# A recurrent block with routed experts: two 128x512 operations move from GpSimd to VectorE, the small roots change engine, and all four instruction lists are written in a new order

## The chip, the cores and the metric

One core of one Trainium2 chip runs the whole program. The metric is the device time of one execution in microseconds; lower is better. Five engines work side by side, each through its own list of instructions, strictly in that list's order, and they meet at semaphores: TensorE (PE; its weight loads are shown apart as PEld), VectorE (DVE), ScalarE (ACT), GpSimd (POOL) and SyncE (SP), which issues most DMAs.

## The reference

The input x has 32 sequences of 256 tokens with 128 channels, 8192 tokens in all, in fp32. Its normalized form goes through a recurrent block (`s`) and through a layer of one shared and eight routed experts (`g`), and the result is `x + s * silu(g)`.

```python
xn = layernorm(x)
# recurrent block
h = ln(xn);  hx = shift(h)                  # shift: the token before, zero at the start
xk, xv, xr = (h*m + hx*(1-m) for m in (tmk, tmv, tmr))
k, v, sr = xk @ kw.T, xv @ vw.T, sigmoid(xr @ rw.T)
# scan over the tokens of a sequence, with running maximum p and decay w
out = (e1*aa + e2*v) / (e1*bb + e2)         # numerator and denominator of a decayed softmax
x1 = xn + (sr * out) @ ow.T
h = ln(x1);  hx = shift(h)
kk = square(relu((mix of h, hx) @ f_kw.T))  # 512 wide
s = x1 + sigmoid((mix of h, hx) @ f_rw.T) * (kk @ f_vw.T)
# experts
g = shared_swiglu(xn) + swiglu of the one expert with the highest logit, on xn * sigmoid(logit)
return x + s * silu(g)
```

## The kernel before

The tokens are cut into 16 chunks of 512 tokens (two sequences, four tiles of 128 tokens). A chunk of the recurrent block is worked on with channels on the partitions and tokens along the free dimension, so that a tile is 128x512. The kernel has three stretches. In the front every chunk is normalized (`first_stats`, `first`, `first_xn`), transposed, routed (`logits`, `expert_choice`, `expert_rows`), its shared expert is begun, and GpSimd scatters the tokens, 128 rows a piece, into DRAM sorted by expert (`scatter_rows`, 64 pieces, L1613). In the middle 71 expert tiles are loaded, scaled by GpSimd (`scale_rows`, L1620), multiplied on PE (`expert_slot`) and scattered back by GpSimd (`expert_rows_out`, L1625). At the end the routed part is read back, added, gated and stored. The recurrent block of the 16 chunks is woven through all three stretches.

The order of the instructions on each engine is written out by hand: after the functions of an engine's block stands a list of calls such as `state_b(4)`, one per step and chunk, 387 to 472 calls on PE, VectorE and ScalarE. No engine looks ahead of an instruction that waits.

The steps of one chunk of the recurrent block, in the order of the data, with the engine: `make_z1` (VectorE, L2049), `z1_transpose` (PE), `make_h1` (ScalarE, L954), **`make_d1` (GpSimd, L1590)**, the difference `D1` of `h` and its shift, `time_mixes` (VectorE, L2057, three mixes), `key`, `value`, `receptance` (PE), `running_max` and `differences` (VectorE), `decays` (ScalarE, three Exp), `weighted_values`, `state_b`, `state_a`, `present_value`, `den_and_num` (VectorE), `make_tn` (VectorE, L2115), `inverse_of_den` (ScalarE, Ln and Exp), **`make_rw` (GpSimd, L1606)**, the product of the numerator and the inverse, `attention_out` (PE, L398), `make_x2` (VectorE, sum and statistics), `rstd_of_x2` (GpSimd, L1599, a power of -0.5 on 128x4 values), `bias_of_x2` (VectorE, L2140), `make_z2`, `z2_transpose`, `make_h2`, `channel_mixes` (VectorE, the difference at L2148 and two mixes at L2151), the wide layer (`ffn_key`, `ffn_relu`, `ffn_square`, `ffn_value`) and `make_s` (VectorE, L2159 and L2162). `second_rstd` makes the roots of a second normalization, in three parts: chunk 0 on GpSimd, chunks 1 to 3 and chunks 4 to 15 on ScalarE as an Ln and an Exp. ScalarE's functions need table loads, written into its list by hand.

```python
def make_d1(c):
    pool.wait_ge(s_h1, c + 1)
    if c > 0:
        pool.wait_ge(s_mix, 3 * c)
    nc.gpsimd.tensor_tensor(batches(D1[:, :]), now(H1), before(H1), ALU.subtract).then_inc(s_d1, 1)
def make_rw(c):
    pool.wait_ge(s_tn, c + 1)
    pool.wait_ge(s_iq, c + 1)
    if c > 0:
        pool.wait_ge(s_att, c)
    nc.gpsimd.tensor_tensor(RW[:, :], NUM, LQ[:, :], ALU.mult).then_inc(s_rw, 1)
```

Of the kernel before, what the change touches and what calls it, by code (L numbers as in the profile page):

```python
# [48 lines left out]
def program(nc, x, vecs, cst, att_w, f_kw, f_vw, gate_w, sh_up, sh_dn, ex_w, out):  # L49
# [7 lines left out]
    with ctx:  # L57
# [134 lines left out]
        def vec(n):  # L192
            return VEC[:, n:n + 1]
# [143 lines left out]
        def _(pe):  # L337
            def first_transpose(c):
                pe.wait_ge(s_xn, c + 1)
# [6 lines left out]
            def logits(c):  # L346
                pe.wait_ge(s_xt, c + 1)
# [24 lines left out]
            def key(c):  # L372
                pe.wait_ge(s_mix, 3 * c + 1)
# [17 lines left out]
            def attention_out(c):  # L391
                pe.wait_ge(s_rw, c + 1)
# [20 lines left out]
            def ffn_key(c, q):  # L413
                if q == 0:
# [21 lines left out]
            def shared_down(m):  # L436
                pe.wait_ge(s_hs, 2 * m + 2)
# [19 lines left out]
            def shared_part(m, q):  # L457
                if q == 0:
# [60 lines left out]
            pe.wait_ge(s_w, 16 * 2)  # L519
            first_transpose(0)  # L520
            z1_transpose(0)
            pe.wait_ge(s_wu, 16)
            shared_part(0, 0)
            first_transpose(1)
            pe.wait_ge(s_wc, 16 * 2)
            logits(0)
            shared_part(0, 1)
            pe.wait_ge(s_wd, 16)
            shared_part(1, 0)
            first_transpose(2)  # L530
            logits(1)
            pe.wait_ge(s_wa, 16)
            key(0)
            first_transpose(3)
            logits(2)
            logits(3)
            receptance(0)
            first_transpose(4)
            shared_part(1, 1)
            logits(4)  # L540
            first_transpose(5)
            shared_part(2, 0)
            logits(5)
            first_transpose(6)
            routing_prefix(0)
            value(0)
            logits(6)
            shared_part(2, 1)
            first_transpose(7)
            logits(7)  # L550
            shared_part(3, 0)
            first_transpose(8)
            z1_transpose(1)
            shared_part(3, 1)
            first_transpose(9)
            logits(8)
            shared_part(4, 0)
            first_transpose(10)
            logits(9)
            first_transpose(11)  # L560
            key(1)
            routing_prefix(1)
            first_transpose(12)
            shared_part(4, 1)
            logits(10)
            first_transpose(13)
            logits(11)
            logits(12)
            value(1)
            shared_part(5, 0)  # L570
            first_transpose(14)
            receptance(1)
            logits(13)
            shared_part(5, 1)
            routing_prefix(2)
            first_transpose(15)
            z1_transpose(2)
            shared_part(6, 0)
            key(2)
            pe.wait_ge(s_half, 1)  # L580
            attention_out(0)
            shared_part(6, 1)
            logits(14)
            receptance(2)
            logits(15)
            shared_part(7, 0)
            routing_prefix(3)
            z1_transpose(3)
            shared_part(7, 1)
            shared_part(8, 0)  # L590
            z2_transpose(0)
            value(2)
            shared_part(8, 1)
            shared_part(9, 0)
            shared_part(9, 1)
            key(3)
            ffn_receptance(0)
            value(3)
            pe.wait_ge(s_wf, 16 * 2)
            ffn_key(0, 0)  # L600
            ffn_key(0, 1)
            ffn_value(0, 0)
            ffn_key(0, 2)
            z1_transpose(4)
            ffn_key(0, 3)
            ffn_value(0, 1)
            attention_out(1)
            shared_part(10, 0)
            ffn_value(0, 2)
            receptance(3)  # L610
            shared_part(10, 1)
            z2_transpose(1)
            shared_down(10)
            ffn_value(0, 3)
# [2087 lines left out]
```

## Time and profile before

| | before |
|---|---|
| median of 3 timed runs (lowest to highest) | 472.0 us (471.44 to 476.53) |
| span of the profiled execution | 482.7 us |
| PE busy | 435.8 us (90%) |
| VectorE busy | 405.1 us (84%) |
| ScalarE busy | 344.8 us (71%) |
| GpSimd busy | 312.6 us (65%) |
| first and last expert product on PE | 165.4 and 403.6 us |

The profile shows one execution. A busy time is the time in which an engine has an instruction running. In a row of a group the first figure behind the bar is the busy time of all its instructions, then the mean of one in ns, and behind the second bar the idle time of the engine just ahead of them with the work that ended it. The granted clock is given as a share of TensorE's full speed, 2.4 GHz.

### The profile page before, as it was taken

The page shows a single profiled execution, that of the slowest core. Times are in us where ns is not written, and L with a number is a line of the kernel's source. Part 1 is how long each engine was busy: PE and PEld are TensorE (multiplying, and loading weights), DVE is VectorE, ACT ScalarE, POOL GpSimd, SP SyncE. Part 2 cuts the span into 40 slices and gives each one's busy share as a digit, 9 for nine tenths or more (in the row PEclk, how much of TensorE's full clock was granted, in tenths as well). Part 3 has the DMA queues.
Part 4 walks back from the last instruction along what each step waited for, and adds up shares of the span by engine and source line. Part 5 has one row for each costly group of instructions (what it writes and reads, how often), then busy time and mean ns, then how long its engine had stood idle before and what let it go on. Part 6 is the DMA issues. An engine that isn't in the chain of part 4 may idle for free. (4 is left out here: it accounts for less than half of the span.)

```text
span 482.7 us, 9423 instructions
## 1 busy us (share of the span) xinstructions
PE 435.8 (90%) x2635; PEld 328.2 (68%) x2635; DVE 405.1 (84%) x905; ACT 344.8 (71%) x669; POOL 312.6 (65%) x300
## 2 busy tenths in 40 slices
PE   2998889966897999989999999998899999789995
PEld 1665666633464778687977878786779695547673
DVE  4798977946996899999998887989987999988474
ACT  4687756624676959877896969785877887965743
POOL 6326887572888668748778677769586976337230
PEclk9998966997999999999999999999999999989998
DMA  8221671110361156335445553546545560689632
GB/s 242 67 79 55 176 295 40 35 45 17 88 202 41 51 141 201 110 115 158 143 145 169 174 152 116 176 134 189 152 142 172 168 175 19 161 175 186 67 37 73
DMA packets 55202, 61.30 MB, mean 127 GB/s; under 512 B 5920, under 2 KB 43297, under 8 KB 55088
## 3 DMA queue, kind: packets, MB, share of 16 engines
q1 hardware_dynamic: 43536, 48.71, 34.5%
q0 software_dynamic: 11184, 11.94, 11.2%
q8 instruction: 21, 0.34, 0.3%
q14 instruction: 29, 0.24, 0.2%
q10 hardware_dynamic: 432, 0.08, 0.1%
HBM read 46.97 MB, written 17.59 MB: 134 GB/s over the span
## 5 line engine op out<-in xcount | busy, mean ns | idle before, releaser
L1625 POOL DMA_INDIRECT routed_out<-xh,xs x71 | 86.2, 1214 | 24.2 <-issue 15.2
L486 PEld LDWEIGHTS bank_ring<-xh,ew 128*128 128x128 f32 x568 | 70.6, 192 | 16.9 <-issue 14.4
L1613 POOL DMA_INDIRECT tokens_by_expert<-xn,pos x64 | 67.7, 1058 | 19.6 <-issue 17.3
L486 PE MATMUL bank_ring<-xh,ew 128*128 128x128 f32 x568 | 75.8, 276 | 3.5 <-DVE hx L2189 3.4
L431 PEld LDWEIGHTS bank_out<-fvw,kk 128*128 128x128 f32 x512 | 62.2, 192 | 10.7 <-issue 10.2
L431 PE MATMUL bank_out<-fvw,kk 128*128 128x128 f32 x512 | 64.6, 275 | 0.6 <-ACT kk L1013 0.6
L1620 POOL TENSOR_SCALAR xs<-xs 128x128 f32<-128x128 f32 x71 | 60.0, 850 | 6.8 <-DMA xs<-tokens_by_expert 5.2
L500 PE MATMUL bank_ring<-ew,hx 128*128 128x128 f32 x284 | 43.3, 275 | 0.0
L1044 ACT ACTIVATE xh<-bank_ring 128x256 f32<-128x256 f32 (+1 forms) x75 | 27.6, 368 | 17.5 <-PE bank_ring L500 11.2
L1013 ACT ACTIVATE kk<-rk 128x512 f32<-128x512 f32 x64 | 39.3, 625 | 0.4
L500 PEld LDWEIGHTS bank_ring<-ew,hx 128*128 128x128 f32 x284 | 37.6, 192 | 1.0 <-issue 0.5
L1599 POOL TENSOR_TENSOR x_sm<-x_sm,minus_half 128x4 f32<-128x4 f32 x16 | 19.6, 1227 | 27.7 <-DVE x_sm L2135 27.5
L986 ACT ACTIVATE z<-x,x_sm 128x128 f32<-128x128 f32 x64 | 26.3, 483 | 11.8 <-DVE x_sm L2140 10.2
L2189 DVE TENSOR_TENSOR hx<-px,bank_ring 128x256 f32<-128x256 f32 x71 | 28.6, 411 | 6.8 <-ACT px L1034 5.8
L421 PE MATMUL bank_fa<-xk,fkw 128*128 128x512 f32 x64 | 33.6, 607 | 0.8 <-DVE xk L2151 0.8
L421 PE MATMUL bank_fb<-xk,fkw 128*128 128x512 f32 x64 | 33.6, 607 | 0.1
L1637 POOL DMA_DIRECT2D out<-xn x13 | 17.1, 1509 | 24.0 <-DVE xn L2207 17.8
L1590 POOL TENSOR_TENSOR d<-h 128x512 f32<-128x512 f32 x16 | 17.7, 1106 | 22.4 <-ACT h L954 22.3
L1034 ACT ACTIVATE px<-bank_ring 128x256 f32<-128x256 f32 x71 | 26.5, 381 | 7.3 <-PE bank_ring L486 6.5
L470 PE MATMUL bank_ring<-xt,sup 128*128 128x512 f32 x44 | 26.9, 699 | 5.2 <-ACT tg L1023 3.1
L925 ACT ACTIVATE xn<-xi,nb,rs 128x128 f32<-128x128 f32 x64 | 26.2, 484 | 5.3 <-DVE nb L1948 5.3
L441 PEld LDWEIGHTS bank_ring<-sdn,hs 128*128 128x128 f32 x176 | 22.1, 200 | 10.1 <-DVE hs L2170 7.2
(181 smaller groups left out, 1080.3 us busy)
## 6 DMA issues: line engine op xcount, KB each, us to landing
ew<-ex_w SPq DMA_DIRECT2D x71, 384.0 KB
xi<-x SPq DMA_DIRECT2D x19, 256.0 KB, 2.9
xs<-tokens_by_expert SPq DMA_DIRECT2D x71, 66.0 KB
ew<-routed_out SPq DMA_DIRECT2D x16, 256.0 KB, 3.3
out<-x SPq DMA_DIRECT2D x2, 1664.0 KB
out<-xn POOLq DMA_DIRECT2D x13, 256.0 KB, 6.2
routed_out<-xh,xs POOLq DMA_INDIRECT x71
tokens_by_expert<-xn,pos POOLq DMA_INDIRECT x64
```

The costliest lines, as they stand in the source:

```text
L421: nc.tensor.matmul((FA, FB)[q % 2][:, :], part(FKW, q, P), XK2[:, :], start=True, stop=True)\
L431: last = nc.tensor.matmul(part(BO, j, CH), KK[:, q * CHUNK + j * P:q * CHUNK + (j + 1) * P], part(FVW, q, CH), start=(q + j == 0), stop=(q ...
L470: nc.tensor.matmul(ring(5 * m + 3 * q + 1)[:, :], part(SUP, EQ + q, P), part(XT, m, CHUNK), start=True, stop=True).then_inc(s_su, 1)
L486: last = nc.tensor.matmul(part(GU[n % 2], q, P), part(w, q, P), xt[:, 0:P], start=True, stop=True)
L500: last = nc.tensor.matmul(BX[:, P:P + CH], part(h, q, P), part(w, 2 * EQ + q, CH), start=(q == 0), stop=(q == EQ - 1))
L1013: nc.scalar.activation(part(KK, q, CHUNK), part(RK, q % 2, CHUNK), ACT.Square).then_inc(s_kk, 1)
L1034: nc.scalar.activation(PX[n % 2][:, :], GU[n % 2][:, 0:EF], ACT.Silu).then_inc(s_px, 1)
L1044: nc.scalar.activation(XH[n % NXH][:, a:b], BX[:, a:b], ACT.Copy).then_inc(s_xh, 1)
L1613: nc.gpsimd.indirect_dma_start(xs_dram, bass.IndirectOffsetOnAxis(ap=POS[:, t:t + 1], axis=0), XN[:, t * XROW:(t + 1) * XROW], None).then_ ...
L1620: nc.gpsimd.tensor_scalar(xs[:, 0:CH], xs[:, 0:CH], xs[:, CH + 1:CH + 2], None, ALU.mult).then_inc(s_xsc, 1)
L1625: nc.gpsimd.indirect_dma_start(routed_dram, bass.IndirectOffsetOnAxis(ap=XS[(n - 2) % NXS][:, CH:CH + 1].bitcast(i32), axis=0), XH[n % NXH ...
L2189: nc.vector.tensor_tensor(HX[n % NHX][:, :], PX[n % 2][:, :], GU[n % 2][:, EF:2 * EF], ALU.mult)\
```

## The change

1. `make_d1` goes from GpSimd into `time_mixes` on VectorE: the subtraction stands right ahead of the three mixes, which wait for it. Each mix now waits only for the product of the chunk before that read its own tile (k, v or r), where all three waited for r.
2. `make_rw` goes from GpSimd to VectorE, as a call of its own in the list.
3. `second_rstd` for chunk 0 and for chunks 1 to 3 runs on GpSimd as a power of -0.5; the last part, chunks 4 to 15, stays on ScalarE.
4. `running_max(0)` waits for the negated decay and the constants, where `decay_of_state` held all of VectorE for them. `state_b` and `state_a` wait for `den_and_num` of the chunk before, and `shared_out` for the logits of its chunk.
5. The waits for weights move from the lists into the functions that read the weights. ScalarE's table loads become calls (`logs`, `silus`), 20 of each where there were 19.
6. The lists of PE, ScalarE, GpSimd and VectorE are in a new order. SyncE's list is as it was.

```diff
@@ GpSimd
-            def make_d1(c):
-                pool.wait_ge(s_h1, c + 1)
-                if c > 0:
-                    pool.wait_ge(s_mix, 3 * c)
-                nc.gpsimd.tensor_tensor(batches(D1[:, :]), now(H1), before(H1), ALU.subtract).then_inc(s_d1, 1)
-
-            def second_rstd_of_first():
-                b = R2_PARTS[1] * TPC
-                pool.wait_ge(s_v2, 3)
-                nc.gpsimd.tensor_tensor(R2[:, 0:b], V2[:, 0:b], NH[:, 0:b], ALU.pow).then_inc(s_r2, 2)
+            def second_rstd(k):
+                a, b = R2_PARTS[k] * TPC, R2_PARTS[k + 1] * TPC
+                pool.wait_ge(s_v2, 3 * k + 3)
+                nc.gpsimd.tensor_tensor(R2[:, a:b], V2[:, a:b], NH[:, 0:b - a], ALU.pow).then_inc(s_r2, 2)
...
-            def make_rw(c):
-                pool.wait_ge(s_tn, c + 1)
-                pool.wait_ge(s_iq, c + 1)
-                if c > 0:
-                    pool.wait_ge(s_att, c)
-                nc.gpsimd.tensor_tensor(RW[:, :], NUM, LQ[:, :], ALU.mult).then_inc(s_rw, 1)
@@ VectorE
             def time_mixes(c):
+                dve.wait_ge(s_h1, c + 1)
+                nc.vector.tensor_tensor(batches(D1[:, :]), now(H1), before(H1), ALU.subtract).then_inc(s_d1, 1)
                 dve.wait_ge(s_d1, c + 1)
-                if c > 0:
-                    dve.wait_ge(s_r, c)
-                for dst, m in ((XK, V_TMK), (XV, V_TMV), (XR, V_TMR)):
+                for dst, m, read in ((XK, V_TMK, s_k), (XV, V_TMV, s_v), (XR, V_TMR, s_r)):
+                    if c > 0:
+                        dve.wait_ge(read, c)
                     nc.vector.scalar_tensor_tensor(batches(dst[:, :]), batches(D1[:, :]), vec(m), before(H1),
                                                    ALU.mult, ALU.add).then_inc(s_mix, 1)
...
             def state_b(c):
                 dve.wait_ge(s_e1, c + 1)
+                if c > 0:
+                    dve.wait_ge(s_num, c)
...
+            def make_rw(c):
+                dve.wait_ge(s_tn, c + 1)
+                dve.wait_ge(s_iq, c + 1)
+                if c > 0:
+                    dve.wait_ge(s_att, c)
+                nc.vector.tensor_tensor(RW[:, :], NUM, LQ[:, :], ALU.mult).then_inc(s_rw, 1)
@@ ScalarE
             def shared_out(m):
+                act.wait_ge(s_lg, m + 1)
                 act.wait_ge(s_sd, m + 1)
```

Of the new order two places are shown. The first is GpSimd's list in the front, from the scatters of the second group of chunks on, before; `rs` is the root of the first normalization, `x_sm` that of `x2`, and the DMAs are the row scatters.

```order
36 L1613 DMA tokens_by_expert<-xn,pos 67456x132 x4
37 L1606 TENSOR_TENSOR rw<-den_num,lq 128x512
38 L1613 DMA tokens_by_expert<-xn,pos 67456x132 x3
39 L1590 TENSOR_TENSOR d<-h 128x512
40 L1613 DMA tokens_by_expert<-xn,pos 67456x132 x9
41 L1599 TENSOR_TENSOR x_sm<-x_sm,minus_half 128x4
42 L1613 DMA tokens_by_expert<-xn,pos 67456x132 x7
43 L1590 TENSOR_TENSOR d<-h 128x512
44 L1613 DMA tokens_by_expert<-xn,pos 67456x132 x10
45 L1606 TENSOR_TENSOR rw<-den_num,lq 128x512
46 L1613 DMA tokens_by_expert<-xn,pos 67456x132 x4
47 L1599 TENSOR_TENSOR x_sm<-x_sm,minus_half 128x4
```

The same place with the change, from the first scatter on:

```order
23 L1620 DMA tokens_by_expert<-xn,pos 67456x132 x6
24 L1602 TENSOR_TENSOR rs<-ve,minus_half 128x4
25 L1620 DMA tokens_by_expert<-xn,pos 67456x132 x8
26 L1602 TENSOR_TENSOR rs<-ve,minus_half 128x4
27 L1620 DMA tokens_by_expert<-xn,pos 67456x132 x2
28 L1602 TENSOR_TENSOR rs<-ve,minus_half 128x4 x2
29 L1620 DMA tokens_by_expert<-xn,pos 67456x132 x21
30 L1611 TENSOR_TENSOR x_sm<-x_sm,minus_half 128x4
31 L1620 DMA tokens_by_expert<-xn,pos 67456x132 x18
32 L1611 TENSOR_TENSOR x_sm<-x_sm,minus_half 128x4
33 L1620 DMA tokens_by_expert<-xn,pos 67456x132 x9
```

Between the scatters only small roots are left; the root of `x2` of chunk 0 stands behind 37 scatters and that of chunk 1 behind 55.

The second place is VectorE's list in the middle, before, from `make_tn` of chunk 6 (L2115) on; `hx` is an expert product (L2189), L2148 and L2151 are `channel_mixes`, L2159 and L2162 are `make_s`, L2057 is `time_mixes`.

```order
369 L2115 SCALAR_TENSOR_TENSOR den_num<-tr,den_num 128x512
370 L2094 SCALAR_TENSOR_TENSOR bb_aa<-e,ev 128x514
371 L2049 TENSOR_TENSOR z<-xn,r 128x512
372 L2189 TENSOR_TENSOR hx<-px,bank_ring 128x256 x2
373 L2110 TENSOR_TENSOR den_num<-bb_aa,q_and_q_value 128x1024
374 L2148 TENSOR_TENSOR d<-h 128x512
375 L2151 SCALAR_TENSOR_TENSOR xr<-d,vectors,h 128x512
376 L2151 SCALAR_TENSOR_TENSOR xk<-d,vectors,h 128x512
377 L2159 SCALAR_TENSOR_TENSOR xi<-tf,bank_out 128x512
378 L2162 SCALAR_TENSOR_TENSOR xn<-xi,x_0 128x4x128
379 L2057 SCALAR_TENSOR_TENSOR xk<-d,vectors,h 128x512
380 L2057 SCALAR_TENSOR_TENSOR xv<-d,vectors,h 128x512
```

With the change `make_tn` of chunk 6 is row 374 (L2099 now), followed by `bias_of_x2` of chunk 5, two expert products and the mixes with their new subtraction (L2029); the rows from there to the new product `rw` of chunk 6 (L2107) are:

```order
380 L2034 SCALAR_TENSOR_TENSOR xr<-d,vectors,h 128x512
381 L2139 TENSOR_TENSOR d<-h 128x512
382 L2142 SCALAR_TENSOR_TENSOR xr<-d,vectors,h 128x512
383 L2142 SCALAR_TENSOR_TENSOR xk<-d,vectors,h 128x512
384 L2180 TENSOR_TENSOR hx<-px,bank_ring 128x256
385 L2150 SCALAR_TENSOR_TENSOR xi<-tf,bank_out 128x512
386 L2153 SCALAR_TENSOR_TENSOR xn<-xi,x_0 128x4x128
387 L2083 TENSOR_TENSOR q_and_q_value<-q_and_q_value,bank_v 128x512
388 L2064 TENSOR_TENSOR ev<-e,bank_v 128x2x256
389 L2044 SCALAR_TENSOR_TENSOR pp<-vectors,bank_k 128x256 x2
390 L2180 TENSOR_TENSOR hx<-px,bank_ring 128x256
391 L2107 TENSOR_TENSOR rw<-den_num,lq 128x512
```

Sixteen rows lie between `make_tn` and `rw` of the chunk; `den_and_num` of the next chunk, which overwrites its numerator, has moved behind `rw`.

## Rows read from the trace of the kernel before

**Rows 1.** The page, part 1: busy us, share of the span 482.7 us, instructions.

```profile
PE 435.8 (90%) x2635; PEld 328.2 (68%) x2635; DVE 405.1 (84%) x905; ACT 344.8 (71%) x669; POOL 312.6 (65%) x300
```

**Rows 2.** Stretches: length, busy us of PE, PEld, DVE, ACT, POOL; granted clock; DMA.

```profile
0.00:98.00 98.00, 82.03 (x394) 56.12 (x394) 78.52 (x291) 66.01 (x133) 61.15 (x70) 0.90 0.39 122
98.00:113.00 15.00, 7.52 (x34) 4.05 (x33) 5.07 (x16) 4.04 (x10) 9.98 (x11) 0.92 0.14 45
113.00:165.40 52.40, 47.20 (x231) 30.24 (x231) 45.73 (x90) 36.02 (x59) 35.44 (x32) 0.96 0.27 84
165.40:403.60 238.20, 231.25 (x1627) 191.71 (x1626) 217.09 (x401) 187.87 (x380) 178.20 (x168) 1.00 0.51 150
403.60:482.70 79.10, 67.80 (x354) 46.12 (x352) 58.65 (x112) 50.83 (x91) 27.81 (x21) 0.96 0.61 107
```

**Rows 3.** Timeline, GpSimd in the front: start, length, instruction, idle ahead with releaser.

```profile
40.43 1.24 POOL L1613 DMA_INDIRECT tokens_by_expert<-xn,pos  x1 [2.30 <-DVE pos L2017]
...
88.13 1.04 POOL L1590 TENSOR_TENSOR d<-h 128x512 f32<-128x512 f32 x1 [3.65 <-ACT h L954]
...
119.75 1.04 POOL L1590 TENSOR_TENSOR d<-h 128x512 f32<-128x512 f32 x1 [9.12 <-ACT h L954]
...
161.22 1.14 POOL L1620 TENSOR_SCALAR xs<-xs 128x128 f32<-128x128 f32 x1 [4.10 <-DMA xs<-tokens_by_expert]
```

**Rows 4.** Groups by line, VectorE: count, busy us, mean ns, idle before.

```profile
L2089 DVE TENSOR_TENSOR_SCAN bb_aa<-e 128x514 f32<-128x514 f32 x16 | 19.7, 1230 | 0.0
L2162 DVE SCALAR_TENSOR_TENSOR xn<-xi,x 128x512 f32<-128x512 f32 x16 | 16.4, 1024 | 0.5
L2057 DVE SCALAR_TENSOR_TENSOR xv<-d,vectors,h 128x512 f32<-128x512 f32 x16 | 12.3, 771 | 0.0
L2148 DVE TENSOR_TENSOR d<-h 128x512 f32<-128x512 f32 x16 | 10.9, 684 | 1.9 <-ACT h L994 1.9
```

**Rows 5.** Groups by line: GpSimd, and two of VectorE that waited for it.

```profile
L1620 POOL TENSOR_SCALAR xs<-xs 128x128 f32<-128x128 f32 x71 | 60.0, 850 | 6.8 <-DMA xs<-tokens_by_expert 5.2
L1606 POOL TENSOR_TENSOR rw<-den_num,lq 128x512 f32<-128x512 f32 x16 | 22.2, 1385 | 10.5 <-DVE den_num L2115 4.4 <-ACT lq L979 3.2 <-PE bank_fb L398 1.8
L1599 POOL TENSOR_TENSOR x_sm<-x_sm,minus_half 128x4 f32<-128x4 f32 x16 | 19.6, 1227 | 27.7 <-DVE x_sm L2135 27.5
L1590 POOL TENSOR_TENSOR d<-h 128x512 f32<-128x512 f32 x16 | 17.7, 1106 | 22.4 <-ACT h L954 22.3
...
L2110 DVE TENSOR_TENSOR den_num<-bb_aa,q_and_q_value 128x1024 f32<-128x1024 f32 x16 | 19.9, 1241 | 1.2 <-POOL rw L1606 1.2
...
L2057 DVE SCALAR_TENSOR_TENSOR xk<-d,vectors,h 128x512 f32<-128x512 f32 x16 | 12.6, 786 | 3.8 <-POOL d L1590 3.8
```

**Rows 6.** Single lines of VectorE: shortest, median and longest in ns; first and last start.

```profile
L2162 DVE SCALAR_TENSOR_TENSOR xn<-xi,x x16: 691/693/2393, 152.9 to 477.7; 128x512 f32<-128x512 f32 x16
L2148 DVE TENSOR_TENSOR d<-h x16: 667/682/693, 126.5 to 466.7; 128x512 f32<-128x512 f32 x16
```

**Rows 7.** Timeline at three places, VectorE and GpSimd.

```profile
57.75 1.77 DVE L1948 SCALAR_TENSOR_TENSOR nb<-mv,rs 128x4 f32<-128x4 f32 x1
...
211.66 2.39 DVE L2162 SCALAR_TENSOR_TENSOR xn<-xi,x 128x512 f32<-128x512 f32 x1
...
212.22 1.28 POOL L1606 TENSOR_TENSOR rw<-den_num,lq 128x512 f32<-128x512 f32 x1
...
398.70 1.80 DVE L2162 SCALAR_TENSOR_TENSOR xn<-xi,x 128x512 f32<-128x512 f32 x1
```

**Rows 8.** Groups by line, PE and a table load of ScalarE, with idle time before.

```profile
L410 PE MATMUL bank_fb<-att,xr 128*128 128x128 f32 x128 | 18.1, 287 | 2.8 <-DVE xr L2151 2.0 <-issue 0.8
L374 PE MATMUL bank_k<-xk,att 128*128 128x512 f32 x32 | 16.7, 605 | 1.5 <-DVE xk L2057 1.5
L404 PE MATMUL bank_fb<-consts,z 128*128 128x128 f32 x64 | 10.0, 278 | 2.7 <-ACT z L986 2.7
...
L1050 ACT ACT_TABLE_LOAD x1 | 1.3, 1283 | 2.2 <-issue 2.2
```

More of the change, by code:

```diff
@@ L661, in _ @@
             ffn_key(3, 1)
-            key(6)
             ffn_key(3, 2)
             ffn_key(3, 3)
+            expert_slot(11)
+            value(6)
+            attention_out(4)
             expert_slot(12)
-            value(6)
-            receptance(6)
-            attention_out(4)
             ffn_value(3, 0)
-            expert_slot(13)
             ffn_value(3, 1)
@@ L760, in _ @@
             z2_transpose(8)
-            receptance(10)
             expert_slot(40)
@@ L909, in _ @@
             ffn_key(15, 2)
+            final_sum(15)
             ffn_key(15, 3)
@@ L1104, in _ @@
-            inverse_of_den(0)
-            first_xn(14)
-            nc.scalar.preload_act_table_set("silu_and_others")
-            shared_part(5, 0)
+            shared_part(2, 1)
+            first_xn(10)
+            first_xt(8)
+            make_h1(1)
+            receptance(0)
+            first_xn(11)
+            shared_part(3, 0)
+            shared_part(3, 1)
+            first_xt(9)
+            first_xt(10)
+            shared_part(4, 0)
+            first_xn(12)
+            shared_part(4, 1)
@@ L1108, in _ @@
+            scores(1)
+            first_xt(11)
+            logs()
+            decays(1)
+            inverse_of_den(0)
+            make_h1(2)
+            first_xt(12)
+            silus()
+            shared_part(5, 0)
+            first_xn(13)
+            shared_part(5, 1)
+            first_xn(14)
+            first_xt(13)
+            halve_output_weights()
             first_xn(15)
-            receptance(1)
             first_xt(14)
-            shared_part(5, 1)
             scores(2)
-            make_h1(2)
@@ L1261, in _ @@
-            ffn_square(4, 3)
-            nc.scalar.preload_act_table_set("silu_and_others")
-            expert_silu(20)
+            silus()
+            expert_silu(18)
+            expert_silu(19)
+            make_h1(8)
+            make_z2(5)
+            receptance(7)
+            expert_silu(20)
+            expert_copy(20)
+            make_h2(5)
+            logs()
+            inverse_of_den(6)
             expert_copy(21)
+            silus()
+            ffn_tanh(5)
             expert_silu(21)
-            receptance(7)
@@ L1292, in _ @@
             expert_copy(26)
-            receptance(8)
             make_h2(6)
@@ L1658, in _ @@
             scatter_rows(4)
-            first(11)
             scatter_rows(5)
+            first(12)
             scatter_rows(6)
@@ L1677, in _ @@
             scatter_rows(18)
-            first(15)
             scatter_rows(19)
@@ L2303, in _ @@
+            expert_rows(1)
+            keep_logits(10)
+            weighted_values(1)
+            make_z1(3)
+            first_bias(13)
+            state_b(1)
+            present_value(1)
+            first_bias(14)
+            shared_part(5, 0)
+            make_rw(0)
+            state_a(1)
             keep_logits(11)
-            shared_part(4, 1)
             expert_choice(2)
+            keep_logits(12)
+            shared_part(5, 1)
             first_bias(15)
-            state_b(1)
@@ L2380, in _ @@
             expert_slot(5)
-            differences(5)
-            present_value(4)
-            make_z1(6)
-            expert_slot(6)
             den_and_num(4)
+            make_z1(7)
             make_x2(3)
             make_tn(4)
+            time_mixes(6)
+            make_rw(4)
+            bias_of_x2(3)
+            expert_slot(6)
             expert_slot(7)
+            make_s(2)
+            expert_slot(8)
+            present_value(5)
+            channel_mixes(3)
+            state_b(5)
```

1540 lines of the change are left out of this document (752 added, 788 removed).

## The prediction

> **What bounds the kernel now.** I read four views in this order: the page's busy times, the stretches, the groups by line, and the waits. The page [rows 1] shows two loaded engines, PE at 90% and VectorE at 84%, over GpSimd at 65%. The profiled execution spans 482.7 us; the median of the timed runs is 472.0 us, 10.7 us less. All sums below are differences against 482.7 us, and I carry the difference over to 472.0 us.
>
> The stretches [rows 2] cut the span at the first expert product (165.4 us) and at the last one (403.6 us). Between them PE is busy for 231.25 of 238.2 us, so only about 7 us can be won there unless PE's busy time itself shrinks. In front of 165.4 us PE is busy 82.03 + 7.52 + 47.20 = 136.8 us, and VectorE 78.52 + 5.07 + 45.73 = 129.3 us. No engine is full there, and order and waits set the time. In the stretch 98 to 113 us VectorE does 5.07 us of work in 15, and ScalarE and PE stand as well. Since that hole (15 - 5.07 = 9.9 us on VectorE) is about as long as the profile's excess over the median, I take it as belonging to this one execution and expect nothing from it. After 403.6 us PE is busy for 67.80 of 79.1 us.
>
> What GpSimd does in front is a chain of 64 row scatters that must all land before the first expert tile can be loaded. It starts at 40.43 us, and the first tile is scaled at 161.22 us, the end of a wait of 4.10 us for its load [rows 3]. The subtraction `d` and the product `rw` stand between the scatters. The scatters queued behind it wait while `d` waits for `h`: 3.65 us at 88.13 us and 9.12 us at 119.75 us, the second inside the hole above.
>
> **The change, part by part.** *Added to VectorE:* 16 subtractions `d` and 16 products `rw`, 128x512 each. Forms alike are already there: L2148, the other subtraction, takes 684 ns on average [rows 4]. 32 x 0.684 = 21.9 us. Of these 9 (six `d`, three `rw`) stand ahead of the first expert product in the new order.
>
> *Removed from GpSimd:* `d` 17.7 us and `rw` 22.2 us busy, with 22.4 and 10.5 us of waits ahead of them [rows 5].
>
> *Relief on VectorE.* Some VectorE groups have a mean far over their median: the 16 instructions of L2162 take 1024 ns on average, 693 in the median and 2393 at most [rows 4, 6]; that alone is 16 x 0.331 = 5.3 us. One case shows why: an instruction of L2162 that starts at 211.66 us takes 2.39 us, and GpSimd's `rw` runs inside it, from 212.22 to 213.50 us [rows 7]. I looked at each VectorE instruction that is 0.5 us or more over its group's median: there are 13, the first at 57.75 us and the last at 398.70 us [rows 7], with 15.7 us of excess in all, and every one overlaps an L1606 or an L1590. Both lines go, so I take 15.7 us off. The bounds are 0 (the excess moves to what GpSimd still does) and 17 (the smaller excesses go too).
>
> The Trainium skill (GPSIMD Engine Reference, Specifications) says that GpSimd and VectorE share their SBUF interfaces and that VectorE instructions with two SBUF inputs contend. The 32 added ones have two SBUF inputs, and GpSimd keeps scaling tiles and taking roots. By that rule the added instructions would be stretched too. The row speaks against it: the 16 of L2148 have two SBUF inputs, run while GpSimd is 65% busy, and take at most 693 ns against a median of 682 [rows 1, 6].
>
> *Waits on VectorE that go:* `xk` for `d` 3.8 us and `den_num` for `rw` 1.2 us, together 5.0 us [rows 5]. Net on VectorE: 21.9 - 15.7 - 5.0 = +1.2 us. So VectorE alone brings nothing; what can pay is GpSimd's freed queue.
>
> *The front.* Out of the scatter chain fall four `d` (about 1.2 us each with the gap) and three `rw` (about 1.4), plus the wait of 3.65 us: 4.8 + 4.2 + 3.7 = 12.7 us, without the 9.12 us that belong to the hole. The end sees little of it. The new order puts one set of three mixes (3 x 0.77 us), one state scan (1.2 us) and one `z` and one `ev` (about 0.7 us each, as L2148) more ahead of the first expert product on VectorE, and one `s` (two of 0.7 us) less: 2.3 + 1.2 + 1.4 - 1.4 = 3.5 us [rows 4]. So VectorE has 129.3 + 9 x 0.684 + 3.5 = 139 us in front, less what it is relieved of there. I take 3 of the 12.7 us, bounds 0 and 12.7. The two roots that stay among the scatters (rstd of chunk 0 and of chunk 1) can hold the chain as `d` did; the second stands behind the 55th scatter and needs `x2` of chunk 1, which VectorE reaches late.
>
> *Middle and tail.* PE's own idle time behind the chain that ran over GpSimd is small: 1.5 us ahead of `key` for `xk`, 2.7 us ahead of the transposes of z2, and 2.0 us ahead of the second receptance for `xr` [rows 8], 6.2 us together. I take half, 3 us, since with GpSimd 40 us emptier the small roots of L1599 start sooner; bounds 0 and 6.2.
>
> *The rest costs nothing:* the second root of chunks 1 to 3 moves from ScalarE to GpSimd (about 1.2 us once, by L1599 [rows 5], ahead of the scatters, the first of which waits 2.30 us for VectorE [rows 3]). ScalarE gets two table loads more, 2 x 1.3 us [rows 8], on an engine that is 71% busy; if its slack were gone they would cost 2.6 us. The waits for weights move from the order list into the functions, at c = 0 alone. The scans' new wait for the `den_num` of the chunk before is on the same engine, and that instruction stands ahead of it in the list. The wait of the three mixes splits into k, v and r, which can only come sooner.
>
> Sum: +1.2 - 3 - 3 = -4.8 us, so 482.7 becomes 477.9 us, and 472.0 becomes about **467 us**.
>
> **The rivals.** *A, the front opens.* If the scatter chain was what held the first expert product, all 12.7 us come: +1.2 - 12.7 - 3 = -14.5, 457 us. For it: GpSimd's scatters stand still 3.65 us for `d` [rows 3], and the first tile needs all of them. Against: VectorE reaches its first expert product behind 139 us of its own work.
>
> *B, nothing comes of it.* GpSimd off the path frees nothing that the end waits for, and VectorE's +1.2 us remains: 473 us. For it: PE's idle time in the middle is only 7 us.
>
> *C, contention stays.* GpSimd's remaining tile scaling (60.0 us) and roots (19.6 us) [rows 5] cover 79.6 / 482.7 = 16% of the span. If 16% of the 32 added instructions wait out one of 0.85 us, that is 4.4 us: 471 us. This is the Trainium skill's rule above taken at its word (GPSIMD Engine Reference, Specifications).
>
> *D, slower: VectorE inherits the waits.* `rw` waits for ScalarE's inverse and for PE's `att_out`, `d` for ScalarE's `h`. On GpSimd these waits are 3.2 + 1.8 us and 22.3 - 9.1 = 13.2 us [rows 3, 5], 18.2 us together. On VectorE everything queued behind stands still with them, the expert products too, on which PE's next tile waits. If two thirds are inherited, 12 us, the time is 479 us. It decides from 9.7 us on (then 476.7 us is passed). Against it: the new list puts `rw` several pieces behind `tn`, as the rows of the order show.
>
> **How the numbers follow.** The forecast (463 to 470 us) gets 0.35, A (455 to 462) 0.16, B (471 to 475) 0.22, C (469 to 474) 0.06, D (475 to 485) 0.21. One more unknown lies in all of them: over the first 98 us the granted clock is 0.90 of full speed in the mean [rows 2], which is the lower level (1.2 GHz) for about a fifth of it; a new order there can lose or win a few us. The three timed runs lie 1.1% apart (471.44 to 476.53 us), so 1% is about what can be told from no change: 467.3 to 476.7 us. Faster takes A and about seven tenths of the forecast, 0.41; slower nearly all of D, 0.20; the rest, 0.39, is no change. With cases of both signs, the range is 456 to 480 us; that of the forecast alone is 463 to 470.
>
> **What would show it.** Right: no VectorE product over about 1 us where the median is 0.69, L2162 at 0.7 us throughout; VectorE busy about 411 us (405.1 + 21.9 - 15.7); GpSimd near 274 us busy (312.6 - 17.7 - 22.2 + 1.2); the first expert product a few us earlier, and scatters without breaks but for the roots. Wrong: excess durations still there, now over L1620 (C); long idle times on VectorE ahead of `d` or `rw` (D); the first expert product at the old place while GpSimd waits at a root (B); or a longer stretch at the lower clock.

## The result and the profile after

The changed kernel takes 450.25 us in the median (448.64 to 451.58), the kernel before 471.72 us beside it: a ratio of 0.956, 95% interval 0.952 to 0.959. It is faster by 21.5 us, where 4.8 us were forecast, and lies 5.8 us under the range. Single runs in a slower state of the chip are left out of the ratios, one of the kernel before (476.53 us, without which its median is 471.44 us), one each of the experiments f1 and h2, and those of f1 and h2 also out of the times given for them. The page's busy times after, which answer to [rows 1]:

```profile
PE 421.9 (94%) x2635; PEld 322.4 (72%) x2635; DVE 404.1 (90%) x937; ACT 344.4 (77%) x669; POOL 273.9 (61%) x269
```

VectorE does 32 instructions more in 1 us less than in [rows 1], and GpSimd is at the 274 us of the forecast. Three lines of VectorE, each with shortest, median and longest duration, answer to [rows 6]: the last step of `make_s` (L2162 before), the moved subtraction and the moved product.

```profile
L2153 DVE SCALAR_TENSOR_TENSOR xn<-xi,x x16: 691/692/730, 129.5 to 444.2; 128x512 f32<-128x512 f32 x16
L2029 DVE TENSOR_TENSOR d<-h x16: 679/684/774, 20.7 to 376.3; 128x512 f32<-128x512 f32 x16
L2107 DVE TENSOR_TENSOR rw<-den_num,lq x16: 662/684/706, 71.3 to 419.3; 128x512 f32<-128x512 f32 x16
```

The excess is gone, and the new instructions take the 0.684 us that they were given.

The stretches, cut at the first expert product and at the last, answer to [rows 2] (columns as there):

```profile
0.00:146.20 146.20, 126.49 (x648) 85.36 (x649) 127.35 (x401) 104.49 (x197) 99.42 (x103) 0.99 0.36 116
146.20:382.30 236.10, 234.64 (x1650) 194.15 (x1649) 222.04 (x432) 194.77 (x391) 152.12 (x149) 1.00 0.50 152
382.30:449.20 66.90, 60.72 (x340) 42.94 (x338) 54.72 (x107) 45.18 (x84) 22.32 (x18) 0.98 0.70 126
```

The prediction's profile was a long execution (482.7 us), so the kernel before was profiled once more.

> The kernel before, profiled once more, to see which of its stretches repeat. Theory H (the hole at 98 to 113 us and the half clock from 62.8 to 79.9 us belonged to that one execution): a span near 470 us, the first expert product on TensorE near 155 us in place of 165.4, and about 80% or more of TensorE's busy time per 15 us between 98 and 113 us. Theory F (they are the front as this kernel always runs it): first expert product after 162 us and VectorE idle for 8 us or more around scatter 30.

It spans 471.7 us. First the stretch that held the hole, then front, middle and tail:

```profile
98.00:113.00 15.00, 12.14 (x50) 6.91 (x49) 13.80 (x32) 10.59 (x18) 12.18 (x12) 0.93 0.17 54
0.00:155.50 155.50, 131.27 (x656) 86.81 (x657) 128.16 (x394) 105.72 (x200) 108.86 (x112) 0.96 0.35 110
155.50:392.30 236.80, 230.96 (x1627) 191.80 (x1626) 215.59 (x401) 187.87 (x380) 178.63 (x168) 1.00 0.52 151
392.30:471.70 79.40, 68.12 (x354) 45.56 (x352) 58.71 (x113) 50.91 (x91) 27.80 (x21) 0.96 0.60 106
```

Between 98 and 113 us VectorE works 13.80 us, not 5.07: the hole did belong to that one execution. Against this profile the front went from 155.5 to 146.2 us (-9.3), the middle from 236.8 to 236.1 (-0.7), the tail from 79.4 to 66.9 (-12.5). The middle is as long as before, but TensorE does 23 instructions and 3.7 us more in it, and 8 fewer in the front and 14 fewer in the tail. Of the 31 instructions (6.5 us) that VectorE does more there, 22 are the moved ones. VectorE's busy time as a whole, 402.5 us here, is 1.6 us lower than after.

Where VectorE stood idle shows best in its waits: what it waited for, us in total, times, longest. The kernel before (second profile), then after, all rows of 0.9 us or more that end on TensorE, ScalarE or GpSimd:

```profile
DVE x L2125 <- PE bank_fb L398: 7.4, 9, 3.3
DVE xi L2159 <- PE bank_out L431: 7.0, 4, 3.6
DVE hx L2189 <- ACT px L1034: 6.7, 10, 1.7
DVE xk L2057 <- POOL d L1590: 5.6, 5, 1.9
DVE hs L2181 <- ACT tg L1030: 4.2, 2, 2.1
...
DVE hs L2170 <- PE bank_ring L470: 3.0, 4, 1.3
DVE ew L1985 <- PE bank_out L354: 2.8, 3, 1.6
DVE nb L1948 <- POOL rs L1584: 2.8, 3, 1.2
DVE xn L2207 <- ACT xt L1048: 2.3, 1, 2.3
DVE xt L2201 <- PE bank_ring L515: 2.1, 1, 2.1
DVE hs L2170 <- ACT tg L1023: 1.8, 2, 1.1
DVE d L2148 <- ACT h L994: 1.7, 4, 0.7
DVE x_sm L2140 <- POOL x_sm L1599: 1.2, 3, 0.7
DVE den_num L2110 <- POOL rw L1606: 0.9, 1, 0.9
```

```profile
DVE x_sm L2131 <- POOL x_sm L1611: 7.9, 8, 2.4
DVE xi L2150 <- PE bank_out L441: 5.1, 4, 3.7
...
DVE d L2139 <- ACT h L1001: 3.8, 8, 1.0
DVE pp L2044 <- PE bank_k L380: 3.3, 5, 1.1
DVE nb L1923 <- POOL rs L1602: 1.6, 2, 1.1
DVE ew L1958 <- PE bank_out L358: 1.2, 1, 1.2
DVE hs L2172 <- PE bank_ring L466: 1.1, 2, 0.9
DVE hx L2180 <- ACT px L1042: 0.9, 3, 0.5
```

With the smaller rows of the same view, VectorE's waits for TensorE and ScalarE fall from 39.7 to 17.7 us, by 22 us; those for GpSimd from 11.2 to 9.5 us, since a new one of 7.9 us, for the roots of `x2`, stands where `d` was waited for.

### The profile page after: what moved, and what is told of

Its sections match the earlier page's. It is cut to its first block, busy times and chain, and to the rows that moved or that the text cites. A ratio compares the mean times of both kernels' runs of the same rounds, so it can differ in the third digit from the quotient of the medians.

```text
span 449.2 us, 9420 instructions
## 1 busy us (share of the span) xinstructions
PE 421.9 (94%) x2635; PEld 322.4 (72%) x2635; DVE 404.1 (90%) x937; ACT 344.4 (77%) x669; POOL 273.9 (61%) x269
## 4 chain that ended last, share of the span: by engine, by line
PE 72%; POOL 8%; DVE 6%; ACT 6%; issue 6%; DMA 1%; SPq 0%; POOLq 0%; DVEq 0%; ACTq 0%
PE bank_ring L500 13%; PE bank_out L441 11%; PE bank_ring L514 6%; POOL tokens_by_expert L1620 6%; PE bank_fb L431 6%; PE bank_fa L431 6%; PE bank_fb L418 3%; PE bank_fb L406 3%; PE bank_k L380 2%; PE bank_fa L395 2%; PE bank_ring L529 2%; PE bank_ring L463 2%; PE bank_ring L466 2%; PE bank_v L387 2%; PE bank_ring L478 2%
## 5 line engine op out<-in xcount | busy, mean ns | idle before, releaser
L1632 POOL DMA_INDIRECT routed_out<-xh,xs x71 | 83.6, 1177 | 39.5 <-ACT xh L1052 25.0
L1620 POOL DMA_INDIRECT tokens_by_expert<-xn,pos x64 | 70.0, 1094 | 21.1 <-issue 18.3
L1627 POOL TENSOR_SCALAR xs<-xs 128x128 f32<-128x128 f32 x71 | 57.5, 816 | 31.6 <-DMA xs<-tokens_by_expert 30.9
L441 PE MATMUL bank_out<-fvw,kk 128*128 128x128 f32 x512 | 63.5, 275 | 0.0
L1052 ACT ACTIVATE xh<-bank_ring 128x256 f32<-128x256 f32 (+1 forms) x75 | 27.7, 369 | 11.2 <-PE bank_ring L514 9.5
L1602 POOL TENSOR_TENSOR rs<-ve,minus_half 128x4 f32<-128x4 f32 x16 | 17.7, 1108 | 20.0 <-DVE ve L1917 19.9
L453 PEld LDWEIGHTS bank_ring<-sdn,hs 128*128 128x128 f32 x176 | 21.0, 192 | 10.6 <-DVE hs L2161 8.0
L484 PE MATMUL bank_ring<-xt,sup 128*128 128x512 f32 x44 | 25.2, 657 | 1.8 <-DVE hs L2161 1.6
```

The source lines that it names most:

```text
L441: last = nc.tensor.matmul(part(BO, j, CH), KK[:, q * CHUNK + j * P:q * CHUNK + (j + 1) * P], part(FVW, q, CH), start=(q + j == 0), stop=(q ...
L1052: nc.scalar.activation(XH[n % NXH][:, a:b], BX[:, a:b], ACT.Copy).then_inc(s_xh, 1)
L1620: nc.gpsimd.indirect_dma_start(xs_dram, bass.IndirectOffsetOnAxis(ap=POS[:, t:t + 1], axis=0), XN[:, t * XROW:(t + 1) * XROW], None).then_ ...
L1627: nc.gpsimd.tensor_scalar(xs[:, 0:CH], xs[:, 0:CH], xs[:, CH + 1:CH + 2], None, ALU.mult).then_inc(s_xsc, 1)
L1632: nc.gpsimd.indirect_dma_start(routed_dram, bass.IndirectOffsetOnAxis(ap=XS[(n - 2) % NXS][:, CH:CH + 1].bitcast(i32), axis=0), XH[n % NXH ...
```

## The experiments

**Moves and order apart.** One kernel (e1) has the old order with both moves, one (e2) the new order without them. Both have the changed waits of points 4 and 5 of the change; the roots of chunks 1 to 3 (point 3) are on GpSimd in e2 alone.

```diff
@@ e1, VectorE's old order, one of 16 places (GpSimd's list loses make_d1 and make_rw)
             bias_of_x2(3)
+            make_rw(4)
             expert_slot(8)
@@ e2, GpSimd's new order, two of 32 places (VectorE loses its subtraction and make_rw)
             scatter_rows(43)
+            make_d1(3)
             scatter_rows(44)
...
             expert_rows_out(4)
+            make_rw(4)
             scale_rows(12)
```

> The old order on every engine; only the shifted difference and the numerator product go from GpSimd to VectorE, the product at the place in VectorE's order at which GpSimd ran it in the profile of before. Theory M (the moves carry the gain: VectorE's 512-wide products run at 0.68 us instead of up to 2.4 us, and GpSimd's queue is rid of 32 instructions): 450 to 458 us. Theory O (the new order carries it, and the moves pay for themselves only: 21.9 us added, 15.7 us of stretch and 5.0 us of waits saved): 469 to 475 us. In both VectorE's longest product after the first 20 us is below 0.9 us and its busy time 400 to 412 us.

> The new order on every engine, with the shifted difference and the numerator product back on GpSimd, each put in GpSimd's order where its inputs were ready in the profile of after. Theory M: 466 to 474 us, VectorE's products stretched again (the sum of what lies over their median 12 us or more). Theory O: 450 to 458 us with the same stretch. Theory I (order and moves need each other, since the new order leaves GpSimd room that the two steps fill up again): 470 us or more here, and little gain from the moves in the old order either.

The moves alone took 469.5 us (ratio to before 0.994, interval 0.990 to 0.998), the order alone 470.8 us (0.996, 0.991 to 1.000). Neither carries the gain; it comes from both together. In e2, VectorE waits for GpSimd again:

```profile
DVE x_sm L2174 <- POOL x_sm L1624: 13.8, 10, 4.2
DVE xk L2077 <- POOL d L1608: 12.7, 8, 2.8
...
DVE nb L1968 <- POOL rs L1602: 1.6, 2, 1.1
```

These are 28.1 us against 9.5 us after. The places on GpSimd in e2, by when the inputs were ready, and those of the product on VectorE in e1, by where GpSimd had run it, are one choice each; other places weren't tried.

**One move taken back at a time**, in the new order, at the places of e2.

```diff
@@ g1 
             expert_rows_out(4)
+            make_rw(4)
             scale_rows(12)
@@ g2
             scatter_rows(43)
+            make_d1(3)
             scatter_rows(44)
```

> The new order with the shifted difference on VectorE and only the numerator product back on GpSimd, at the places of the kernel with the new order and no moves (470.8 us). Its products caused 11.5 us of that kernel's 20.4 us of stretch. Theory C (stretch is what counts, and it is paid in full): 450 + 11.5 = 462 us or more. Theory W (VectorE's 12.7 us of waiting for d was the loss, which this kernel doesn't have): 450 to 456 us.

> The new order with the numerator product on VectorE and only the shifted difference back on GpSimd. It caused 3.8 us of stretch in the kernel with both, and VectorE waited 12.7 us for it there. Theory C: 452 to 457 us. Theory W: 460 us or more, VectorE waiting 8 us or more for d.

458.4 us (ratio 0.971, 0.964 to 0.978) and 457.3 us (0.968, 0.961 to 0.976): 8.1 and 7.1 us lost, 20.5 us with both. The product costs through stretch (VectorE busy 412.5 us with 16 instructions fewer), the subtraction through waiting: VectorE is busy only 399.3 us, but stands for `d`:

```profile
DVE xk L2054 <- POOL d L1608: 12.3, 8, 2.8
```

**Idle work on GpSimd**, which nobody reads, added to the kernel after at the places of e2.

```diff
@@ GpSimd, f1 and g3
+            def idle(c):
...
+                nc.gpsimd.tensor_tensor(XI[1][:, :], CST[:, 128:640], CST[:, 256:768], ALU.subtract).then_inc(s_idle, 1)
@@ GpSimd, f2 and g4
+                nc.gpsimd.tensor_scalar(XI[1][:, 0:192], CST[:, 128:320], NH[:, 0:1], None, ALU.mult).then_inc(s_idle, 1)
```

> The kernel after, in full, plus 27 subtractions of two 512-wide inputs on GpSimd that nobody reads, at the places at which the kernel with the new order and no moves ran d (from chunk 3) and rw (chunks 1 to 14). Theory C (what the new order alone lost is VectorE's products stretched while GpSimd reads two inputs): VectorE's time over its medians rises from 2.6 us to 10 us or more, and the time to 456 us or more. Theory Q (it is GpSimd's queue: roots and rows stand behind the added work): 455 us or more here and with one-input work of like length, VectorE's time over its medians below 5 us in that one. Theory W (it is VectorE waiting for d and rw themselves): both kernels within 3 us of 450.

> The kernel after, plus 27 multiplications of one 192-wide input by a column on GpSimd at the same places, about as long each as the subtractions. Theory C: 449 to 452 us, VectorE's time over its medians 2 to 4 us. Theory Q: as slow as with the two-input work, VectorE's wait for GpSimd's roots up from 7.9 us to 12 us or more. Theory W: 449 to 453 us.

They took 481.6 us (ratio 1.022, 1.014 to 1.030) and 461.5 us (0.976, 0.967 to 0.985), but both tails were about 7 us longer: the buffer that the idle work writes is one into which SyncE loads x for the last chunks, and that load waited for the last idle instruction. So both ran again without those behind the last experts.

> The two-input idle work once more, 24 of its 27 subtractions, with none behind the last experts, so that the loads of x for the last chunks, which waited for the last of them, start in time (it was 482.4 us with a tail 6.5 us longer than after's 67.0). Theory C: 468 to 478 us, tail 67 to 69 us, middle still 250 us or more against after's 236. If the late loads made most of the loss: below 458 us.

> The one-input idle work once more, 24 of 27, none behind the last experts. With the loads in time 461.5 - 6.7 = 455 us is left. Theory C: 450 to 456 us, VectorE's time over its medians below 5 us. Theory Q (occupying GpSimd is what costs): 458 us or more.

471.2 us (ratio 1.000, 0.996 to 1.004) and 453.5 us (0.961, 0.954 to 0.968): 20.9 and 3.2 us above the kernel after, with GpSimd occupied almost alike (307.7 and 297.5 us):

```profile
L1612 POOL TENSOR_TENSOR xi<-consts 128x512 f32<-128x512 f32 x24 | 32.4, 1348 | 0.4
```

```profile
L1612 POOL TENSOR_SCALAR xi<-consts,minus_half 128x192 f32<-128x192 f32 x24 | 27.8, 1159 | 0.6 <-POOL xi L1612 0.2
```

So it is not the occupied GpSimd but what its reads do to VectorE, whose busy time rises to 433.1 us with two inputs and to 405.9 us with one. A place in the timeline of the two-input kernel:

```profile
297.96 2.47 DVE L2142 TENSOR_TENSOR rw<-den_num,lq 128x512 f32<-128x512 f32 x1
298.55 3.00 POOL L1612 TENSOR_TENSOR xi<-consts 128x512 f32<-128x512 f32 x2
300.35 0.41 DVE L2215 TENSOR_TENSOR hx<-px,bank_ring 128x256 f32<-128x256 f32 x1
300.68 1.43 DVE L2064 TENSOR_TENSOR d<-h 128x512 f32<-128x512 f32 x1
```

Two idle instructions stretch `rw` and `d`; the expert product between them, which reads PSUM, keeps its 0.41 us. In this kernel 24 VectorE instructions are 0.5 us or more over the median of their line; each overlaps one of the 24 idle ones, and none reads PSUM. Of these, 22 read two SBUF tiles; the other two are TENSOR_SCALAR with one (one of them the `dd` of 512 columns, 1.89 us where the median is 0.49). The two kinds of idle work differ in the number of inputs and in their width, and the runs do not tell these apart.

**The same idle work in the old order with both moves.**

```diff
@@ GpSimd's old order, one of 24 places
             scatter_rows(41)
+            idle(3)
             scatter_rows(42)
```

> Old order with both moves (469.5 us) and 24 subtractions of two 512-wide inputs on GpSimd that nobody reads, at the places at which GpSimd ran d (from chunk 3) and rw (chunks 1 to 12) in the kernel before. The same work cost the new order 20.9 us. Theory S (the old order has waits on VectorE that swallow the stretch, which is why the moves brought only 2.3 us in it): below 478 us, with a stretch of 12 us or more over VectorE's medians and less waiting than without it. Theory E (stretch costs either order the same, and the moves brought little in the old order because its rw now holds VectorE): 485 us or more.

> Old order with both moves and 24 one-input multiplications, 192 wide, on GpSimd at the same places. They cost the new order 3.2 us. Theory S: 468 to 473 us, stretch below 5 us. Theory Q (GpSimd's time, not the stretch, binds the old order): 475 us or more.

490.6 us (ratio 1.036, 1.028 to 1.043) and 472.5 us (0.999, 0.994 to 1.004): 21.1 and 3.0 us above e1, within the noise what the new order paid. The old order swallows no stretch (VectorE's waits for TensorE and ScalarE are 36.9 us in e1 and 38.0 us with the two-input work), and theory S falls.

Put together, VectorE's busy time and its waits for GpSimd make one load, in us (from each kernel's profiled execution), beside the median times:

```
kernel                          busy   waits   load    time   time - load
before                         402.5    11.2  413.7   471.7      58.0
e1 old order, moves            406.2     5.0  411.2   469.5      58.3
h1 e1 + two-input idle work    429.0     5.0  434.0   490.6      56.6
after                          404.1     9.5  413.6   450.3      36.7
g4 after + one-input idle      405.9    13.2  419.1   453.5      34.4
g2 after, d on GpSimd          399.3    22.9  422.2   457.3      35.1
g1 after, rw on GpSimd         412.5     8.1  420.6   458.4      37.8
e2 after, both on GpSimd       406.8    28.1  434.9   470.8      35.9
g3 after + two-input idle      433.1     7.4  440.5   471.2      30.7
```

The last column is in part bookkeeping: what of the time is neither work on VectorE nor its waiting for GpSimd is its waiting for others, its small gaps and the difference between the profiled execution and the median. So the 22 us by which VectorE's waits for TensorE and ScalarE fell come back in it by arithmetic. What the runs add is that this rest stays nearly the same when load is put on, 57 to 58 us in the old order and 34 to 38 us in the new (30.7 in g3). Added load comes through in the time: 21.1 of 22.8 us in h1, 20.9 of 26.9 us in g3, where the waits for TensorE and ScalarE fell by another 7.5 us. The kernels with parts of the new order, further down, have loads of 411.6 to 413.3 us and 42 to 51 us on top. The moves change the load little in the old order, and in the new order they hold it down. No run shows that less load than the kernel after has would bring a gain.

**Which part of the order.** All four kernels have both moves. Each engine follows one order up to a point and then does what is left in the other order.

```diff
@@ TensorE, e3 against after, the first places behind the cut
             receptance(4)
+            ffn_value(1, 3)
             expert_slot(-1)
...
             expert_slot(1)
-            ffn_value(1, 3)
-            z2_transpose(2)
-            key(5)
             expert_slot(2)
@@ TensorE, f3 against e1, the first places behind the cut
             ffn_key(12, 0)
+            ffn_key(12, 1)
+            key(15)
+            value(15)
             expert_slot(71)
-            key(15)
```

> Both moves on VectorE throughout; each engine runs the new order up to the point that it reached at 146.2 us of the profile of after (first expert product), and what is left in the old order. Theory front (the gain is made ahead of the first expert product): 450 to 457 us, first expert product at 143 to 149 us. Theory rest (it is made behind): first expert product at 143 to 149 us, but a time of 458 us or more, with more TensorE idle time after 146 us than the 7 us of before's middle.

> Both moves on VectorE, the old order up to where each engine stood at the end of the last expert product, and what is left in the new order. Theory T (the order of the tail gains by itself: TensorE's four gaps of 0.8 to 2.2 us behind the last experts, 5.9 us, go, and the half clock behind them): 460 to 464 us against 469.5 us with the old tail, tail below 74 us. Theory P (the new tail is short because the new middle has already done part of its work): 466 us or more, and TensorE's gaps return.

> Both moves on VectorE, the old order up to where each engine stood at 165.4 us of the profile of before (first expert product), and what is left in the new order. Theory additive (front and rest gain apart): 469.5 - 12.5 = 457 us, give or take 2, first expert product near 151 us as with the old order. Theory joint (the new rest needs the state that the new front leaves): 462 us or more.

> Both moves on VectorE; new order up to the first expert product, the old order for what the kernel before does up to the last one, new order behind. Theory additive: 469.5 - 6.7 (new front) - 6.8 (new tail) = 456 us, so that the middle's own new order is worth the other 6 us. Theory joint: 452 us or less, the middle's order worth nothing by itself.

Against e1's 469.5 us the new front alone brings 6.7 us (462.8; ratio to before 0.978, 0.970 to 0.986), the new tail alone 6.8 us (462.7; 0.978, 0.971 to 0.986), both together 15.2 us (454.3; 0.961, 0.953 to 0.969), and the middle's own order another 4.0 us (450.3). The old front with the new rest stands at 460.4 us (0.973, 0.965 to 0.980). So the new front is worth 6.7 us ahead of the old rest and 10.1 us ahead of the new one; f4 lies between its two theories. The intervals are some 4 us wide to each side, and the kernel after itself took 450.3 and, further down, 448.5 us on two chips, so these are shares of about a third, a third and a fifth, no finer.

In the tail the cause shows on TensorE. Its waits behind the last experts, in the kernel before and with the new tail (f3):

```profile
PE bank_fb L410 <- DVE xr L2151: 2.0, 1, 2.0
PE bank_fb L404 <- ACT z L986: 1.9, 1, 1.9
PE bank_ring L454 <- DVE hs L2181: 0.8, 1, 0.8
PE bank_fb L398 <- ACT rk L1007: 0.8, 1, 0.8
```

```profile
PE bank_ring L514 <- ACT xh L1052: 0.4, 1, 0.4
PE bank_fb L406 <- ACT rk L1014: 0.4, 1, 0.4
```

None of the four ends on GpSimd, and in e1, where GpSimd's queue is free, they are there as well (2.2, 2.0, 1.0 and 0.8 us). The last of these gaps on TensorE ended at 413.8 us, and 1.0 us later the old tail ran a stretch at 1.2 GHz (columns as in [rows 2]); the mean granted clock of the tail is 0.96 there and in e1, and 0.99 in f3. From e1 to f3 the tail goes from 80.5 to 73.0 us: TensorE is idle 5.15 us less in it and busy 2.35 us less. The stretch at 1.2 GHz:

```profile
414.80:418.20 3.40, 3.40 (x6) 1.34 (x5) 3.40 (x7) 1.31 (x3) 0.04 (x1) 0.50 0.56 168
```

**The new wait for the roots.** In the profile of after, three roots of `x2` started 2 to 12 us after their input, behind scatters and output rows.

```diff
@@ GpSimd, two of three places
+            rstd_of_x2(0)
             scatter_rows(33)
...
-            rstd_of_x2(0)
             scatter_rows(37)
...
+            rstd_of_x2(1)
             scatter_rows(53)
             scatter_rows(54)
-            rstd_of_x2(1)
```

> The kernel after, with the inverse roots of x2's variance of chunks 0, 1 and 6 earlier in GpSimd's order: ahead of scatter 33 instead of 37, 53 instead of 55, and of the output rows of slot 24 instead of behind them. In the profile of after those three started 11.9, 2.5 and 2.0 us after their input was there. Theory R (the root of chunk 1 holds TensorE from 126.3 to 128.3 us, and the half clock from 129.3 to 132.7 us follows that gap): 447 to 449.5 us, gap and half clock gone. Theory N (something else ends last there): 450 to 451 us.

It took 448.3 us (ratio 0.947, 0.941 to 0.952), which looks like 2 us. The kernel after and this one were then run side by side on one chip.

> The kernel after once more, on one chip with the kernel with earlier roots. Both theories: 449 to 452 us; front 143 to 148 us, middle 235 to 237, tail 67.

> The kernel with the three roots earlier in GpSimd's order, beside the kernel after on one chip. Theory R (the earlier roots gain something): 1 to 3 us below the kernel after. Theory N (448.3 us came from the chip or the execution: the gap of 2.0 us ahead of the z2 transposes of chunk 1 was still there): within 0.7 us of it.

448.5 us (0.949, 0.946 to 0.952) and 448.9 us (0.951, 0.948 to 0.954): no gain. VectorE waits for GpSimd 7.6 us in place of 9.3, and the time does not follow those 1.7 us. TensorE's waits between 100 and 135 us become fewer in the profiles (7.1 and 4.6 us in all), but the 2.0 us for `z` that theory R wanted gone are still there. First the kernel after, then the one with earlier roots:

```profile
PE bank_ring L453 <- DVE hs L2161: 2.9, 1, 2.9
PE bank_fb L412 <- ACT z L993: 2.0, 1, 2.0
PE bank_ring L484 <- DVE hs L2161: 1.7, 1, 1.7
PE bank_fb L406 <- ACT rk L1014: 0.5, 1, 0.5
```

```profile
PE bank_fb L412 <- ACT z L993: 3.4, 2, 2.0
PE bank_ring L453 <- DVE hs L2161: 0.7, 1, 0.7
PE bank_fb L406 <- ACT rk L1014: 0.5, 1, 0.5
```

No version beat the kernel after.

## Why the prediction was wrong, step by step

*What bounds the kernel.* The prediction named TensorE and VectorE as the two loaded engines and then looked for what could be won in TensorE's idle time, "only about 7 us" in the middle. The idle work shows that load added to VectorE reaches the time for the most part, in either order (20.9 of 26.9 us and 21.1 of 22.8 us). The Trainium skill (Perfetto Trace Analysis, Identifying the Most-Contended Engine) bears on how such a page is read: the matmul row's busy share is a poor measure of how close TensorE is to its limit, for which the share of peak arithmetic and the weight loads are to be taken instead, while for VectorE occupancy counts. By weight loads, VectorE with 84% and not TensorE with 90% (weight loads 68%) was first in [rows 1]. The added load agrees with that.

*Relief on VectorE:* right in kind and place, and nearly in size. All that VectorE's instructions took over the medians of their groups was 21.1 us in the prediction's profile (18.3 in the second) and is 3.7 us after: 17.4 us less (14.6), where 15.7 were taken and 17 was the bound. The busy time was still forecast too high, 411 us against 404.1. The records of neighbouring instructions overlap (durations of 456.3 us in all make 405.1 us busy before, 460.4 make 404.1 after), so the added instructions raise it by less than the 21.9 us of the sum.

*Waits that go:* `d` and `rw` are waited for no more. Missed was that the roots of `x2`, now among unbroken runs of scatters and rows, hold VectorE for 7.9 us, 1.2 us before.

*Net of the moves, +1.2 us:* measured in the old order, load -2.5 us and time -2.3 us. Sign missed, but small as forecast; the moves by themselves are indeed worth next to nothing.

*"What can pay is GpSimd's freed queue":* this is the step that failed. The kernel with the old order and both moves has the freed queue, GpSimd busy 272.3 us, and gains 2.3 us. What paid is the rewritten order, 19.2 us on top of the moves, and the prediction priced that order only by what GpSimd had held up. The two terms that should have held it were mis-sized for that reason. *The front*, 3 of 12.7 us, was bounded by the scatter chain; the new order's front is worth about 7 us. *Middle and tail*, 3 of at most 6.2 us, counted TensorE's waits whose chain ran over GpSimd; 12.5 us came between e3 and after, about 7 of them in the tail. Most of the 2.7 us for `z` and the 2.0 us for `xr` that the prediction put behind GpSimd are gaps of the tail, 1.9 and 2.0 us, and both stayed in e1 with the queue free. In the profile the root of that chunk had ended on GpSimd at 404.2 us, and VectorE came to its next step, `bias_of_x2`, only at 406.2 us. Both bounds together, with the net, reach 472.0 + 1.2 - 18.9 = 454.3 us, still 4 us too high.

*The hole:* right, as the second profile shows. *The rest at nothing:* nothing in the waits after speaks against it.

*The rivals.* A (the front opens, 457 us) came nearest, but for another reason than the scatter chain: in e1 that chain ends 5.8 us sooner (last scatter at 140.0 instead of 145.8 us) and the time falls by 2.3 us. In f3 and f4, whose front is that of e1 at a lower clock (0.96 in place of 0.98), it ends 2.7 and 3.1 us sooner than before, and the first expert product comes 1.3 and 1.7 us sooner. So the freed chain does bring the front something, but nothing like 12.7 us. B is close to what the moves alone do. C fell: tile scaling and roots stretch the new instructions by at most 90 ns (L2029 above). The page's rule behind it (the Trainium skill, GPSIMD Engine Reference, Specifications) shows itself all the same where GpSimd reads two wide tiles: of the 24 instructions stretched by the idle work 22 have two SBUF inputs, and none reads PSUM. D did not happen in the kernel after, but e2 and g2 show its price from the other side: 12 us of waiting for `d` and 7.1 us of time.

*The clock:* the front's mean granted clock rose from 0.92 of full speed in the first profile and 0.96 in the second to 0.99. How much of the front's 7 us is clock and how much waits was not told apart; in e1 the old front ran at 0.98 and in 151.0 us, in f3 at 0.96 and in 153.8 us. What the middle's own order brings was not taken apart either.

## What to carry to other kernels

Find the engine whose load the time follows, and add its waits for the engine from which work is moved: that sum priced the moves and the idle work here within 6 us, and the rest of that engine's idle time has to be looked at by itself, since it is there that the new order gained. When a diff also rewrites the order of every list, bound its gain by all that this engine waits for from anyone, stretch by stretch (39.7 us here), and not by the waits that hang on the moved work. And profile the kernel before twice: one execution's hole or slow clock is easily taken for the kernel's.

## What the runs showed of the hardware

In g3 a GpSimd instruction with two 512-wide inputs lengthened a VectorE instruction of 0.69 us to as much as 2.47 us, by 1.8 us, more than its own 1.3 us, even where VectorE's had begun 0.6 us earlier by the records (spans on GpSimd are rough). Not every overlap did this: a `z` at 146.30 us kept its 0.69 us under a GpSimd instruction that began at 146.34 us. One input of 192 columns for about as long (1.16 us) did nothing of the kind: VectorE's busy time rose by 1.8 us over 24 of them, against 29.0 us, and though 21 of the 24 overlapped a wide VectorE instruction with two SBUF inputs, the longest of these was 0.23 us over its median. And both costs came out alike in two different orders (20.9 and 21.1 us; 3.2 and 3.0 us), closer than the intervals of 2 to 4 us to each side allow to tell, so the last tenths are luck.
